# Normalising the second input of a token tower on DVE instead of ACT, with all pieces placed anew in the turns

**Profiler page.** How to read it: one execution, slowest core, us unless ns; L and a number is a source line. 1 busy time by engine, 2 the same in 40 slices (tenths; PEclk the granted TensorE clock), 3 DMA queues, 4 the chain that set the end, 5 groups by cost and what they waited for, 6 DMA issues and landing times.

```text
span 1235.9 us, 23490 instructions
## 1 busy us (share of the span) xinstructions
PE 1077.7 (87%) x6392; PEld 805.2 (65%) x6392; DVE 927.6 (75%) x3320; ACT 806.8 (65%) x2180; POOL 717.9 (58%) x837
## 2 busy tenths in 40 slices
PE   1689999999999999999999999998559469999996
PEld 0477877878777877877778777777349324444442
DVE  2578888888788887888888888775222777888886
ACT  1367788787887878878888778875410025666664
POOL 6466776667666776567766676442000017777776
PEclk9999999999999999999999999999855579999998
DMA  3010001000010001100011000000010002222221
GB/s 107 18 36 9 28 28 54 27 26 26 29 49 26 26 26 39 39 26 26 26 43 35 26 26 26 29 10 10 19 61 1 0 8 85 68 85 68 85 68 42
DMA packets 36090, 45.23 MB, mean 37 GB/s; under 512 B 4432, under 2 KB 20944, under 8 KB 36048
## 3 DMA queue, kind: packets, MB, share of 16 engines
q1 hardware_dynamic: 31952, 36.33, 8.8%
q0 software_dynamic: 4096, 8.40, 2.4%
HBM read 19.02 MB, written 17.30 MB: 29 GB/s over the span
## 4 chain that ended last, share of the span: by engine, by line
PE 36%; DVE 25%; issue 13%; POOL 12%; ACT 11%; DMA 1%; ACTq 0%; DVEq 0%; POOLq 0%; SPq 0%
PE bank L609 5%; ACT on L865 3%; POOL Vn L498 3%; POOL Vn L495 3%; PE bank L619 3%; POOL Vn L496 3%; DVE conv_v L960 3%; DVE on L1125 3%; PE bank L532 2%; PE bank L680 2%; DVE earg L1035 2%; POOL qg L504 2%; PE bank L750 2%; ACT x L873 2%; PE bank L716 2%
## 5 line engine op out<-in xcount | busy, mean ns | idle before, releaser
L750 PE MATMUL bank<-w,kT 128*128 128x512 f32 x512 | 221.4, 594 | 1.0 <-DVE wt L1241 1.0
L750 PEld LDWEIGHTS bank<-w,kT 128*128 128x128 f32 x512 | 95.3, 189 | 126.6 <-issue 103.8
L404 POOL DMA_INDIRECT h_in<-table_dram,idx x128 | 125.0, 977 | 57.5 <-issue 31.1
L919 ACT ACTIVATE Kd<-bank,gcur 128x128 f32<-128x128 f32 x256 | 68.5, 410 | 134.7 <-PE bank L750 94.5
L609 PE MATMUL bank<-T,Bo 128*128 128x128 f32 x768 | 131.4, 294 | 11.8 <-ACT T L836 11.8
L836 ACT ACTIVATE T<-bank 128x512 f32<-128x512 f32 x192 | 113.2, 590 | 40.9 <-PE bank L619 37.6
L437 POOL TENSOR_TENSOR qg<-qT,gam 128x512 f32<-128x512 f32 x32 | 40.6, 1270 | 162.4 <-ACT gam L822 162.4
L619 PE MATMUL bank<-Ym,Ro 128*128 128x128 f32 x768 | 124.2, 284 | 5.3 <-DVE Ym L1096 1.4
L609 PEld LDWEIGHTS bank<-T,Bo 128*128 128x128 f32 x768 | 100.9, 191 | 41.2 <-ACT T L836 39.5
L619 PEld LDWEIGHTS bank<-Ym,Ro 128*128 128x128 f32 x768 | 103.0, 191 | 31.9 <-issue 21.3
L1261 DVE SCALAR_TENSOR_TENSOR PT<-bank,gcur,PT 128x128 f32<-128x128 f32 x384 | 117.1, 347 | 6.7
(11 more groups left out here) (172 smaller groups left out, 2956.2 us busy)
## 6 DMA issues: line engine op xcount, KB each, us to landing
hall<-h_in SPq DMA_DIRECT2D x32, 256.0 KB, 2.3
x_dram<-x2T SPq DMA_DIRECT2D x32, 256.0 KB
kT<-x_dram SPq DMA_DIRECT2D x32, 256.0 KB, 2.6
out_dram<-qg SPq DMA_DIRECT2D x32, 256.0 KB, 2.4
h_in<-table_dram,idx POOLq DMA_INDIRECT x128, 2.5
w<-weights_dram SPq DMA_DIRECT2D x1, 844.5 KB, 4.5
cst<-consts_dram SPq DMA_DIRECT2D x1, 768.0 KB, 6.0
logit_dram<-lg SPq DMA_DIRECT2D x32, 16.0 KB
```

What stands on the lines that cost most here:

```text
L404: pool.indirect_dma_start(out=h_in[:, p, c, :], out_offset=None, in_=table_d, in_offset=bass.IndirectOffsetOnAxis(ap=idx[:, p, c:c + 1], a ...
L750: mm = pe.matmul(bank[2 * c + k][:, :], xb[:, q, c * D:c * D + D], w[:, W_EXP + PE_BANK * k:W_EXP + PE_BANK * (k + 1)], start=True, stop=True)
L919: a = act.activation(part[p][:, e, c], bank[2 * c + 1][:, e * D:e * D + D], ACT.Copy, scale=gcur[:, p, c, 4 + e:5 + e])
```

**Old kernel.**

| what | value |
|---|---|
| median of 3 runs | 1237.88 us (1236.89 to 1239.08) |
| the profiled execution, its own time | 1238.12 us |
| its span in the profile | 1235.9 us |
| PE busy | 1077.7 us (87%) |
| DVE busy | 927.6 us (75%) |
| ACT busy | 806.8 us (65%) |
| POOL busy | 717.9 us (58%) |
| chain that ended last, by engine | PE 36%, DVE 25%, issue 13%, POOL 12%, ACT 11% |

**Task.**

```python
h = jnp.take(idx2vec, x, axis=0)
# attention
y = layernorm(h)
q, k, v = (silu(causal_dwconv(y @ W.T, conv)) for W, conv in ...)      # 4 taps
beta = sigmoid(y @ b.T);  g = -exp(A_log) * softplus(y @ a.T + dt_bias)
# per token: S = S*exp(g); dv = (v - k.S)*beta; S = S + k (x) dv; o = q.S    (q, k l2-normalised)
o = o * rsqrt(mean(o*o) + 1e-5) * o_norm_w * silu(y @ g_proj.T)
h = h + o @ o_proj.T
# experts
x2 = layernorm(h)                          # the second input, called x2 here
gates = sinkhorn(x2 @ gate_weight)         # 8 experts, 8 iterations
# top tokens of each expert go through the expert's matrix, scaled by their gate, added to h
```

**Patch.**

`nb2` and its instruction go, and so do the four activations on ACT. DVE makes `x2` by four `tensor_scalar` operations, each of which subtracts the mean and multiplies by the inverse root. Many pieces of all engines move to other slots. The core of the diff:

```diff
@@ POOL
-                if slot == 129:
+                if slot == 2:
                     inverse_root(rs1[:, :], ve1[:, :], n, s["ln_var"], s["ln_rstd"])
-                if slot == 179:
+                if slot == 33:
                     ... # xn = h_in - mean
-                if slot == 181:
+                if slot == 34:
                     ... # xn = xn * rs1
-                if slot == 196:
+                if slot == 132:      # sq = qT * qT
-                if slot == 49:
+                if slot == 65:       # qg
-                if slot == 177:
+                if slot == 129:      # Ec
-                if slot == 178:
+                if slot == 130:      # rss
-                if slot == 180:
+                if slot == 131:      # R0, select
-                if slot == 193:
+                if slot == 133:      # R0, product
-                if slot == 195:
+                if slot == 161:      # Bo, six copies
-                if slot == 81:
+                if slot == 17:
                     inverse_root(rstd[:, :], ms1[:, :], n, s["ms1_ready"], s["rstd_ready"])
-                if slot == 194:
+                if slot == 177:
                     inverse_root(rs2[:, :], ve2[:, :], n, s["ln2_var"], s["ln2_rstd"])
@@ PE
-                if slot == 177:
+                if slot == 178:      # transposes of xn
-                if slot == 50:
+                if slot == 33:       # projection k
-                if slot == 33:
+                if slot == 18:       # sums of squares of q
-                if slot == 178:
+                if slot == 193:      # transposes of vT
-                if slot == 162:
+                if slot == 177:      # transposes of x2
-                if slot == 193:
+                if slot == 194:      # logits
@@ ACT
-                if slot == 146:
+                if slot == 129:      # vT, silu
-                if slot == 147:
+                if slot == 145:      # gate, silu
-                if slot == 162:
+                if slot == 179:      # ez
-                if slot == 179:
+                if slot == 193:      # lz
-                if slot == 35:
+                if slot == 50:       # E
-                if slot == 34:
+                if slot == 2:        # squares of O, with their sums
-                if slot == 145:
-                    act.wait_ge(s["ln2_bias"], n + 1)
-                    for c in range(NC):
-                        a = act.activation(x2[:, c], hall[:, bass.ds(n, 1), c].rearrange("p a d -> p (a d)"), ACT.Identity,
-                                           bias=nb2[:, c:c + 1], scale=rs2[:, c:c + 1])
-                    a.then_inc(s["x2_ready"], 1)
@@ DVE
+            def normalize(src, mv, rs, dst, n, rstd_, ready):
+
+                dve.wait_ge(rstd_, n + 1)
+                for c in range(NC):
+                    a = dve.tensor_scalar(dst[:, c, :], src[:, c], mv[:, c, 0:1], rs[:, c:c + 1],
+                                          ALU.subtract, ALU.mult)
+                a.then_inc(ready, 1)
...
                                         # taps 1, 2, 3 of q: 17, 33, 34 -> 5, 17, 19
                                         # taps of k: 65, 69, 81 -> 52, 67, 82; of v: 114, 116, 129 -> 113, 114, 129
                                         # ab 145 -> 146; z 162 -> 149; zabs 165 -> 178; sp 177 -> 193
                                         # earg 19 -> 33; cj 68 -> 81; Braw 82 -> 83; PT 161 -> 147; Kd 164 -> 177
-                if slot == 195:
+                if slot == 179:      # Vn, from the transposes of vT
-                if slot == 35:
+                if slot == 18:       # ms1, from the squares of O
-                if slot == 51:
+                if slot == 34:       # on
-                if slot == 83:
+                if slot == 97:       # hall = PD + hall
-                if slot == 97:
+                if slot == 130:
                     dve.wait_ge(s["h2_ready"], n + 1)
                     dve.sem_inc(passed, 1)
                     norm_stats(h, st2, s["ln2_stats"])
-                if slot == 113:
+                if slot == 132:
                     norm_aggr(st2, mv2, n, s["ln2_stats"], s["ln2_aggr"])
-                if slot == 115:
+                if slot == 145:
                     norm_var(mv2, ve2, n, s["ln2_aggr"], s["ln2_var"])
-                if slot == 130:
-                    dve.wait_ge(s["ln2_rstd"], n + 1)
-                    dve.scalar_tensor_tensor(out=nb2[:, :], in0=mv2[:, :, 0], scalar=-1.0, in1=rs2[:, :], op0=ALU.mult,
-                                             op1=ALU.mult).then_inc(s["ln2_bias"], 1)
+                if slot == 148:
+                    normalize(h, mv2, rs2, x2, n, s["ln2_rstd"], s["x2_ready"])
```

More of the change, by code:

```diff
@@ L188, in tower @@
         rs2 = sb("rs2", [D, NC])
-        nb2 = sb("nb2", [D, NC])
         x2 = sb("x2", [D, NC, D])
@@ L257, in tower @@
             t0_p O_ready o_sq ms1_ready rstd_ready on_ready on_tp onT_ready
-            oproj_p h2_ready ln2_stats ln2_aggr ln2_var ln2_rstd ln2_bias x2_ready x2_tp x2T_ready logit_p lg_ready""".split()
+            oproj_p h2_ready ln2_stats ln2_aggr ln2_var ln2_rstd x2_ready x2_tp x2T_ready logit_p lg_ready""".split()
         s = {n: sem(n) for n in names}
@@ L880, in finish_part @@
                     act.activation(x2T[:, p], PD[:, :], ACT.Copy).then_inc(s["x2T_ready"], 1)
-                if slot == 193:
+                if slot == 194:
                     act.wait_ge(s["logit_p"], n + 1)
@@ L974, in project_part @@
             def project_part(slot, n, q, j):
+                if slot == 5:
+                    taps("q", 0, n, (1,))
                 if slot == 17:
-                    taps("q", 0, n, (1,))
-                if slot == 33:
                     taps("q", 0, n, (2,))
-                if slot == 34:
+                if slot == 19:
                     taps("q", 0, n, (3,))
-                if slot == 65:
+                if slot == 52:
                     taps("k", 1, n, (1,))
-                if slot == 69:
+                if slot == 67:
                     taps("k", 1, n, (2,))
-                if slot == 81:
+                if slot == 82:
                     taps("k", 1, n, (3,))
+                if slot == 113:
+                    taps("v", 2, n, (1,))
                 if slot == 114:
-                    taps("v", 2, n, (1,))
-                if slot == 116:
                     taps("v", 2, n, (2,))
@@ L992, in project_part @@
                     taps("v", 2, n, (3,))
-                if slot == 145:
+                if slot == 146:
                     dve.wait_ge(s["gate_p"], n + 1)
@@ L997, in project_part @@
                     dve.tensor_copy(ab[:, :, NC - 1], PD[:, D:GATE]).then_inc(s["ab_sb"], 1)
-                if slot == 162:
+                if slot == 149:
                     dve.wait_ge(s["ab_sb"], n + 1)
                     dve.tensor_scalar(z[:, :], ab[:, 0], w[:, W_DT:W_DT + 1], None, ALU.add).then_inc(s["z_ready"], 1)
-                if slot == 165:
+                if slot == 178:
                     dve.wait_ge(s["z_ready"], n + 1)
@@ L1004, in project_part @@
                                              op1=ALU.max).then_inc(s["zabs_ready"], 1)
-                if slot == 177:
+                if slot == 193:
                     dve.wait_ge(s["z_log"], n + 1)
@@ L1009, in project_part @@
                                              op0=ALU.max, op1=ALU.add).then_inc(s["soft_ready"], 1)
-                if slot == 178:
+                if slot == 194:
                     dve.wait_ge(s["beta_e"], n + 1)
                     dve.tensor_scalar(beta1[:, :], eb[:, :], 1.0, None, ALU.add).then_inc(s["beta_one"], 1)
-                if slot == 193:
+                if slot == 195:
                     dve.wait_ge(s["soft_ready"], n + 1)
                     dve.tensor_scalar(g[:, :], sp[:, :], neg_a[:, 0:1], None, ALU.mult).then_inc(s["g_ready"], 1)
-                if slot == 194:
+                if slot == 196:
                     dve.wait_ge(s["beta_one"], n + 1)
@@ L1023, in product_part @@
                     dve.tensor_copy(G[:, :], G_P).then_inc(s["G_ready"], 1)
-                if slot == 18:
+                if slot == 20:
                     dve.wait_ge(s["Gbc_p"], n + 1)
@@ L1028, in product_part @@
                                       ).then_inc(s["gdiff_ready"], 1)
-                if slot == 19:
+                if slot == 33:
                     dve.wait_ge(s["Gbc_p"], n + 1)
@@ L1044, in product_part @@
                     a.then_inc(s["ssk_ready"], 1)
-                if slot == 52:
+                if slot == 51:
                     dve.wait_ge(s["ssk_ready"], n + 1)
                     dve.tensor_scalar(ss[:, :], ssk[:, :], 1e-6, None, ALU.add).then_inc(s["ss_ready"], 1)
-                if slot == 66:
+                if slot == 65:
                     dve.wait_ge(s["ss_ready"], n + 1)
```

(12 more changed lines are left out.)

**Predicted.** No engine was taken as full: a chain along DVE, ACT and PE set the 25.57 us turn, with PE's 24.0 us capping the gain. A net 0.5 us in about 33 turns gave 16 us, so 1222 us, range 1202 to 1244.

**After the run.** Run time went up by 1.8%.

The kernel after the change takes 1259.7 us (median of 4 runs, 1258.98 to 1261.31), that of before 1237.66 us (4 runs, 1236.89 to 1239.08). The ratio is 1.0179, with a 95% interval of 1.0161 to 1.0196: slower by 22 us.

A forecast was written before the change was run, and what follows sets the result against it.

The forecast's parts named there:

- The step that failed: In the first phase, xn made while POOL waited and earlier squares of O help the order, mostly beside the chain; no cost priced.
- The strongest way to the other side: DVE's new work and its wait at Vn for later transposes lengthen each turn 0.4 us, giving 1251 us; slower: chance 0.26.
- the rest of the sum: First phase: 1.65 us of ACT work leaves the chain, DVE gains at most 1.1; PE's transposes start about 0.5 us earlier.

**Why the prediction was wrong.**

It forecast 1222 us, in a range of 1202 to 1244, and the kernel took 1259.7 us, against 1237.66 before.

**The main cause** is one that the forecast had not priced: POOL's two operations on the normalised first input `xn` were moved to where DVE makes `on`, the normalised and gated output of the attention, by four operations, and both engines read SBUF there. DVE's `on` has two large inputs in SBUF. While POOL worked on `xn`, and on the product `qg` right behind it, two of the four in each turn didn't get on: they took 1.18 and 1.35 us instead of 0.34, and the four 2.97 us instead of 1.13. That is 1.84 us in each of 27 turns, 50 us over the kernel (the busy time of the four rose from 36.3 to 86.0 us), and most of it, though not all, reached the end. `on` lies on the chain that ended last, and DVE's `Ym` and PE's inverse wait behind it. With nothing but the two operations on `xn` moved to behind `qg`, the changed kernel took 1223.7 us, 36 us less, and `on` was back at its old length. The overlap alone, put into the kernel before, cost it 33 us (1271.22 us). With POOL filling memory with a constant in the same slots, so that it wrote SBUF and read none (the first normalisation was left out), `on` stayed at 1.13 us for the four, and the kernel took 1211.7 us. Together these show the cause from both sides.

The section "Who interferes with whom" of the page "SBUF — State Buffer" of the Trainium skill states it as a rule: a VectorE (DVE) instruction with two inputs in SBUF contends with a GpSimd (POOL) instruction that reads SBUF, but not with one that only writes it, and the one that comes second waits until the first is done. The runs agree with it in all three parts, with 1.18 and 1.35 against 0.34 us for the two inputs, 1.13 us for the four beside the fills, and `qg` grown from 1.27 to 1.47 us where DVE's last `on` was already running.

**The step that failed** is the sentence that `xn`, "now made while POOL waited", lies beside the chain. POOL's wait for ACT's `gam`, 31.4 us in seven waits in the trace before, was taken for free room, so the overlap of `xn` with DVE's work was put at nothing. It was free for POOL, but what DVE did in that room wasn't looked at: before, the steps ("taps") of the convolution and other large operations with an input in PSUM; after, `on` too. The forecast took `on` at its old duration wherever it was put. The runs showed 1.84 us a turn more for `on`, and a turn that is 1.38 us longer with `xn` there (26.38 us) than with `xn` behind `qg` (25.00 us).

**The strongest way to the other side** that the forecast named had the right direction but the wrong mechanism. It said that DVE's new work and a wait for PE's later transposes of vT would not be made up for. The wait exists and is 9.9 us in eight turns, but it is as long (10.0 us) in the kernel of 1223.7 us, and DVE's wait for ACT's logarithm `lz` fell from 15.4 to 1.3 us meanwhile. And the new work isn't what cost the time: with only the normalisation moved to DVE, all else as before, the kernel took 1238.36 us, the same as before (ratio 1.0004, 0.9995 to 1.0014), and the 1223.7 us were reached with that work on DVE.

**What held** is the rest of the sum, at least in its size. It was 0.5 us less a turn from the normalisation and the new order together, over 33 turns. In the changed kernel with `xn` moved away the turn is 25.00 us against 25.52, which is 0.52 us less, and the 14 us gained make about 27 such turns; the first turns, in which the stages fill, and the last ones are not bound by this chain. The four operations on DVE took 1.12 us a turn, where the forecast had at most 1.1. That the time of 1223.7 us comes within 2 us of the forecast is luck in part: `xn` lies at other slots there than in the change, and blocks two small operations of DVE instead. With the slots as forecast and POOL's blocking taken away by the fills, the turn was 24.64 us, 0.88 us less than before, and the kernel gained 26 us where the forecast had 16. So the sum had the sign and the rough size of the rest, and left out a term of the opposite sign that is larger: 1.38 us a turn.

**Which part of the rest brings the gain** was not taken apart. It isn't the change of engine by itself, since that alone moved nothing: ACT, freed, waited 14.6 us in eight turns for the copy of `ab` (the inputs of beta and g) that stood behind DVE's normalisation. The gain needs the new order; whether the new order gives it without the change of engine wasn't run.

**The order on DVE has another price, seen by the way.** With `xn` behind `qg` and `on` put before `earg`, from which ACT goes on to its exponentials, `on` was short as well, but the kernel took 1255.47 us: ACT's `gam` waited 1.8 us a turn for `earg`, and DVE in turn 1.2 us for PE's product of k with k. That these waits are the 32 us is read from the trace and wasn't tested.

**What to carry to other kernels.**

Before a piece is put into an engine's idle time, look at what the other engines do at that moment, and above all set POOL's operations that read SBUF against DVE's with two inputs in SBUF: in these runs an idle stretch of POOL was free where DVE's large operations had an input in PSUM (`earg` took 1.11 us beside `xn`), and not where both were in SBUF. An unchanged operation whose mean duration has risen is the first thing to look for when a new order disappoints; here one row of the page named it. And who starts first matters: where POOL has slack, let it be the one that waits, as `qg` did by 0.2 us.

**What the runs showed of the hardware.**

- POOL operations in close succession block DVE anew each time: in the changed kernel one `on` took 1.18 us beside POOL's second operation on `xn`, the next one 1.35 us beside `qg`, and the longest single one 1354 ns. No idle time and no releaser shows it; the wait stands in the trace as the operation's own duration.
- A long record on POOL isn't enough: a POOL operation that reads only 128x4 from SBUF left `on` alone. In the kernel before, POOL's inverse root took 1.00 us, 0.64 us of it beside `on`, whose four operations took their usual 1.13 us:

```profile
450.52 1.00 POOL L391 TENSOR_TENSOR rs<-ve,minus_half 128x4 f32<-128x4 f32 x1
...
450.88 1.13 DVE L1125 SCALAR_TENSOR_TENSOR on<-O,rstd,gate 128x128 f32<-128x128 f32 x4
```

- Very small DVE operations from SBUF to SBUF are hit as well: a copy of 128x4 took 0.46 us beside POOL's `xn`, and 0.14 us without it.
- DVE's normalisation with one large input in SBUF had a mean of 343 ns in the changed kernel, and of 419 ns in the kernel before with only the normalisation moved, up to 529 ns for one. There it ran beside POOL's six copies; in the last three sequences of that kernel it ran without them, and its four operations took 1.11 us instead of 1.43. That the copies did it is argued from the overlap, and wasn't tested.
